# First layer norm of a conv-attention-spectral block: from token rows to channel layout

## What was changed

A product with I - 1/128 takes the mean of the 128 channels from each token, in the channel layout. ScalarE squares the result out of PSUM, a product with 1/128 puts the mean square of each token on all 128 partitions, ScalarE takes the root of that whole tile, and VectorE inverts it and multiplies the centred values out of PSUM into XN. The statistics of one token, which were one number in a row, are now a column of 128 equal ones. Two PSUM banks hold centred chunks and two hold mean squares. The fillers of rows 8 to 11 are gone.

```diff
@@ -159,6 +159,7 @@
         one_row = weights[0:1, 7]
         wqkvT = weights[:, 3:6]
         wprojT = weights[:, 6]
+        centre = weights[:, 8]
         bproj = sb("bproj", [P, 1])
         gate = sb("gate", [P, NE])
         signed_gate = sb("signed_gate", [P, NE])
...
@@ -265,35 +266,16 @@
             w_raw = scratch[:, 12 * M_COLS:12 * M_COLS + 4 * P].rearrange("p (t c) -> p t c", t=4)
             gate_in = sb("gate_in", [P, 2, NE], on=st1)
 
-            rows = wide[:, 0:2 * CH].rearrange("p (s i c) -> p s i c", s=2, i=TILES)
-            bn_ln = sb("bn_ln", [P, 2, TILES, 6], on=st1)
-            mv = sb("mv", [P, 2, TILES, 2], on=st1)
-            root = sb("root", [P, 2, TILES], on=st1)
-            rstd = sb("rstd", [P, 2, TILES], on=st1)
-            offset = sb("offset", [P, 2, TILES], on=st1)
+            squares = wide[:, 0:2 * CH].rearrange("p (s c) -> p s c", s=2)
+            spread = wide[:, 2 * CH:4 * CH].rearrange("p (s c) -> p s c", s=2)
             cstat = sb("cstat", [P, B, 2], on=st1)
             dstat = sb("dstat", [P, 6, B], on=st1)
             psW = ps("psW1", [P, 2, 2 * CH], st1)
             psM = ps("psM1", [P, 2, CH], st1)
             psX = ps("psX1", [P, 2 * CH], st1)
 
-            psR = psW[:].rearrange("p s (h i c) -> p (s h) i c", h=2, i=TILES)[:, 0:3]
-
-            BY_SCALAR = (5, 7)
-            normed_s, offset_s = sem("ln_normed_s"), sem("ln_offset_s")
-
-            def normed_by(c):
-                if c in BY_SCALAR:
-                    return normed_s, BY_SCALAR.index(c) + 1
-                return normed, sum(n not in BY_SCALAR for n in range(c + 1))
-
-
-            def columns_bank(c):
-                return psX[:, 0:CH] if c in BY_SCALAR else psW[:, 1, CH:2 * CH]
+            BANKS = 2
             LAST_UNIT = 3
-
-
-            RESTS = {8: 5, 9: 5, 10: 7, 11: 7}
 
 
             VECTOR_ZEROES = 3712
...
@@ -427,6 +409,8 @@
                                             base=1 - KROWS, pattern=[[0, 1]], channel_multiplier=1).then_inc(low_rows, 1)
                     nc.gpsimd.memset(averager[:], 1.0 / P).then_inc(consts, 1)
                     nc.gpsimd.memset(eps_col[:], EPS).then_inc(consts, 1)
+                    pool.wait_ge(consts, 5)
+                    nc.gpsimd.tensor_tensor(centre[:], ident[:], averager[:], ALU.subtract).then_inc(consts, 1)
 
                     pool.wait_ge(half_rows, 2)
                     pool.wait_ge(low_rows, 3)
...
@@ -545,7 +529,7 @@
                         for _ in range(n):
                             nc.tensor.matmul(psX[:, CH:CH + P], ident[:], averager[:], start=True, stop=True, skip_group_check=True)
 
-                    pe.wait_ge(consts, 5)
+                    pe.wait_ge(consts, 6)
                     keep_busy(9)
                     pe.wait_ge(gn_a, 1)
                     nc.tensor.matmul(psW[:, 1, CH:CH + B], gn_avg[:], dstat[:, 0], start=True, stop=True).then_inc(gmean, 1)
...
@@ -633,32 +617,25 @@
                             last.then_inc(o_mm, 1)
 
 
-                    def to_rows(c):
+                    def centre_tokens(c):
                         pe.wait_ge(o_out, 2 + 4 * LAST_UNIT + c // 2 + 1)
-                        if c >= 3:
-                            pe.wait_ge(*normed_by(c - 3))
-                        for i in range(TILES):
-                            lo = c * CH + i * P
-                            last = nc.tensor.transpose(psR[:, c % 3, i], X[:, 0, lo:lo + P], ident[:])
-                        last.then_inc(rows_mm, 1)
-
-
-                    def to_columns(c):
-                        pe.wait_ge(*normed_by(c))
-                        if c == BY_SCALAR[0]:
-                            pe.wait_ge(t_out, 16 * UNITS)
-                        elif c:
-                            pe.wait_ge(back, c - 1 if c > BY_SCALAR[0] else c)
-                        for i in range(TILES):
-                            last = nc.tensor.transpose(columns_bank(c)[:, i * P:(i + 1) * P], rows[:, c % 2, i], ident[:])
-                        last.then_inc(back_mm, 1)
+                        if c >= BANKS:
+                            pe.wait_ge(back, c - BANKS + 1)
+                        nc.tensor.matmul(psV[:, c % BANKS], centre[:], X[:, 0, c * CH:(c + 1) * CH], start=True, stop=True,
+                                         skip_group_check=True).then_inc(rows_mm, 1)
+
+                    def spread_of_tokens(c):
+                        pe.wait_ge(counted, c + 1)
+                        if c >= BANKS:
+                            pe.wait_ge(rooted, c - BANKS + 1)
+                        nc.tensor.matmul(psV[:, BANKS + c % BANKS], averager[:], squares[:, c % 2], start=True, stop=True,
+                                         skip_group_check=True).then_inc(back_mm, 1)
 
                     def norm(r):
                         if 0 <= r - 2 < NCH:
-                            to_rows(r - 2)
-                        keep_busy(RESTS.get(r, 0))
-                        if 0 <= r - 4 < NCH:
-                            to_columns(r - 4)
+                            centre_tokens(r - 2)
+                        if 0 <= r - 3 < NCH:
+                            spread_of_tokens(r - 3)
 
 
                     def unit(b, cl, another):
...
@@ -757,31 +734,23 @@
                         last.then_inc(weighed, 1)
 
 
+                    def square(c):
+                        act.wait_ge(rows_mm, c + 1)
+                        if c >= 2:
+                            act.wait_ge(back_mm, c - 1)
+                        nc.scalar.activation(squares[:, c % 2], psV[:, c % BANKS], ACT.Square).then_inc(counted, 1)
+
                     def take_root(c):
-                        act.wait_ge(found, c + 1)
+                        act.wait_ge(back_mm, c + 1)
                         if c >= 2:
-                            act.wait_ge(inverted, c - 1)
-                        nc.scalar.activation(root[:, c % 2], mv[:, c % 2, :, 1], ACT.Sqrt, bias=eps_col[:]).then_inc(rooted, 1)
-
-                    def columns_out(c):
-                        act.wait_ge(back_mm, c + 1)
-                        nc.scalar.activation(XN[:, 0, 2 + c * CH:2 + (c + 1) * CH], columns_bank(c), ACT.Copy).then_inc(back, 1)
-
-                    def normalise(c):
-                        act.wait_ge(offset_s, BY_SCALAR.index(c) + 1)
-                        act.wait_ge(back_mm, c - 1)
-                        for i in range(TILES):
-                            last = nc.scalar.activation(rows[:, c % 2, i], psR[:, c % 3, i], ACT.Identity,
-                                                        scale=rstd[:, c % 2, i:i + 1], bias=offset[:, c % 2, i:i + 1])
-                        last.then_inc(normed_s, 1)
+                            act.wait_ge(back, c - 1)
+                        nc.scalar.activation(spread[:, c % 2], psV[:, BANKS + c % BANKS], ACT.Sqrt, bias=eps_col[:]).then_inc(rooted, 1)
 
                     def norm(r):
+                        if 0 <= r - 2 < NCH:
+                            square(r - 2)
                         if 0 <= r - 3 < NCH:
                             take_root(r - 3)
-                        if 0 <= r - 5 < NCH:
-                            columns_out(r - 5)
-                        if r - 3 in BY_SCALAR:
-                            normalise(r - 3)
 
                     def unit(b, cl, another):
                         for r in range(8):
...
@@ -977,44 +946,15 @@
                         step.then_inc(wave_step, 1)
 
 
-                    def count(c):
-                        dve.wait_ge(rows_mm, c + 1)
-                        for i in range(TILES):
-                            last = nc.vector.bn_stats(bn_ln[:, c % 2, i], psR[:, c % 3, i])
-                        last.then_inc(counted, 1)
-
-                    def find(c):
-                        dve.wait_ge(counted, c + 1)
-                        if c >= 2:
-                            dve.wait_ge(rooted, c - 1)
-                        for i in range(TILES):
-                            last = nc.vector.bn_aggr(mv[:, c % 2, i], bn_ln[:, c % 2, i])
-                        last.then_inc(found, 1)
-
-                    def normalise(c):
+                    def norm(r):
+                        c = r - 4
+                        if not 0 <= c < NCH:
+                            return
                         dve.wait_ge(rooted, c + 1)
-                        if c == BY_SCALAR[1]:
-                            dve.wait_ge(normed_s, 1)
-                        nc.vector.reciprocal(rstd[:, c % 2], root[:, c % 2]).then_inc(inverted, 1)
+                        nc.vector.reciprocal(spread[:, c % 2], spread[:, c % 2]).then_inc(inverted, 1)
                         dve.wait_ge(inverted, c + 1)
-                        if c in BY_SCALAR:
-                            nc.vector.scalar_tensor_tensor(out=offset[:, c % 2], in0=mv[:, c % 2, :, 0], scalar=-1.0, in1=rstd[:, c % 2],
```

(24 more changed lines are left out.)

## The program it belongs to

```python
def _ln_t(v, eps=1e-5):                       # over the 128 channels of one token
    m = jnp.mean(v, axis=-1, keepdims=True)
    s = jnp.var(v, axis=-1, keepdims=True)
    return (v - m) / jnp.sqrt(s + eps)

x = x + _L0_conv_ref(_gn(x), w_reduce, b_reduce, w_span, b_span)   # involution: 7x7 taps, dilation 2
t = _to_tokens(x)                                                  # 4 images, 4096 tokens, 128 channels
t = t + _L1_attn_ref(_ln_t(t), w_qkv, w_proj, b_proj)              # windows of 64 tokens, 4 heads
t = t + _L1_ffn_ref(_ln_t(t), ...)                                 # spectral filters and 3 taps
```

## The kernel as it stood

| what | value |
| --- | --- |
| median of 3 runs (lowest to highest) | 481.56 us (477.77 to 484.18) |
| profiled execution, span of its slowest core | 478.8 us |
| spans of its 8 cores | 471.7 to 478.8 us |
| busy share of the span: PE, DVE, ACT, POOL | 86%, 70%, 60%, 31% |
| 126 to 140 us of the span: busy PE, DVE, ACT | 10.55, 12.38, 5.73 of 14 us |
| 140 to 153 us: busy PE, DVE, ACT | 10.03, 7.39, 6.88 of 13 us |
| granted TensorE clock from 126 to 153 us | 1.00 |

### Profiler output for the unedited kernel

How to read it: one execution, slowest core, us unless ns; L and a number is a source line. 1 busy time by engine, 2 the same in 40 slices (tenths; PEclk the granted TensorE clock), 3 DMA queues, 4 the chain that set the end, 5 groups by cost and what they waited for, 6 DMA issues and landing times.

```text
span 478.8 us, 15835 instructions; the slowest of 8 cores (471.7 to 478.8 us)
## 1 busy us (share of the span) xinstructions
PE 411.4 (86%) x6243; PEld 323.6 (68%) x6243; DVE 336.8 (70%) x558; ACT 285.1 (60%) x451; POOL 146.9 (31%) x162
## 2 busy tenths in 40 slices
PE   0578878887768889897679997999999999999987
PEld 0466766776657565565544345888888888888876
DVE  3874796877684678879867867777777777777712
ACT  0265767767535657474658925666666666666612
POOL 7139998796400561111226860000000000000000
PEclk9999989999999989899999998999999999999999
DMA  5400243433000008989894665899899999996002
GB/s 123 173 1 25 75 129 92 114 97 109 4 4 21 5 1 248 277 248 300 175 192 153 207 190 134 137 179 182 157 171 167 163 165 181 168 158 96 1 8 81
DMA packets 51832, 61.18 MB, mean 128 GB/s; under 512 B 6094, under 2 KB 44592, under 8 KB 49456
## 3 DMA queue, kind: packets, MB, share of 16 engines
q1 hardware_dynamic: 51184, 60.15, 55.7%
q10 hardware_dynamic: 576, 0.01, 0.1%
HBM read 40.23 MB, written 19.92 MB: 126 GB/s over the span
## 4 chain that ended last, share of the span: by engine, by line
PE 53%; issue 5%; ACT 5%; DVE 4%; POOL 0%; DVEq 0%; ACTq 0%; POOLq 0%
PE psZT L1701 27%; PE psS L1681 5%; PE psZT L1681 3%; PE psS L1565 2%; PE psZT L1211 2%; PE psZT L1722 2%; PE psZT L1467 2%; PE psZT L1498 1%; PE psS L1451 1%; PE psZT L1484 1%; ACT shared L1846 1%; PE psZT L1415 1%; PE psZT L1433 1%; PE psZT L1422 1%; PE psS L1623 1%
## 5 line engine op out<-in xcount | busy, mean ns | idle before, releaser
L1701 PE MATMUL psZT<-shared,M 128*128 128x256 f16 x1152 | 142.0, 274 | 0.7 <-DVE shared L2165 0.6
L1701 PEld LDWEIGHTS psZT<-shared,M 128*128 128x128 f16 x1152 | 112.7, 98 | 15.5 <-issue 1.4
L2165 DVE SCALAR_TENSOR_TENSOR shared<-psS,scales,shared 128x1024 f16<-128x1024 f32 x64 | 82.0, 1283 | 30.6 <-ACT shared L1903 30.4
L1903 ACT ACTIVATE shared<-psS,scales 128x1024 f16<-128x1024 f32 x64 | 71.1, 1114 | 44.9 <-PE psS L1681 44.9
L2165 DVE SCALAR_TENSOR_TENSOR shared<-psZT,scales,shared 128x1024 f16<-128x1024 f32 x32 | 41.1, 1284 | 14.7 <-ACT shared L1903 14.6
L1903 ACT ACTIVATE shared<-psZT,scales 128x1024 f16<-128x1024 f32 x32 | 35.7, 1114 | 20.2 <-PE psZT L1681 20.2
L743 ACT ACTIVATE win<-psX 100x512 f32<-100x512 f32 x64 | 34.8, 592 | 17.4 <-PE psX L610 17.4
L1376 POOL TENSOR_SCALAR_AFFINE_SELECT shared<-shared 64x1024 f32<-64x1024 f32 x16 | 19.4, 1211 | 77.1 <-ACT shared L1757 76.3
L610 PE MATMUL psX<-weights,strip 128*100 128x128 f32 x256 | 35.2, 280 | 4.2 <-ACT win L743 3.2
L944 DVE COPY wide<-psW 100x1024 f32<-100x1024 f32 (+1 forms) x32 | 33.7, 1085 | 6.9 <-PE psW L594 6.7
L1681 PE MATMUL psS<-filt_room,U 96*128 96x256 f16 x256 | 38.2, 272 | 0.0
(11 more groups left out here) (253 smaller groups left out, 726.0 us busy)
## 6 DMA issues: line engine op xcount, KB each, us to landing
filt<-filt_room SPq DMA_DIRECT2D x16, 768.0 KB, 7.9
filt_room<-filt SPq DMA_DIRECT2D x48, 256.0 KB, 7.1
raw<-m_raw SPq DMA_DIRECT2D x32, 256.0 KB, 2.9
filt_room<-filt SPq DMA_DIRECT2D x48, 128.0 KB, 6.3
ufreq<-shared SPq DMA_DIRECT2D x48, 128.0 KB, 2.3
U<-ufreq SPq DMA_DIRECT2D x48, 128.0 KB, 3.4
U<-ufreq SPq DMA_DIRECT2D x48, 64.0 KB, 4.0
X<-x SPq DMA_DIRECT2D x4, 512.0 KB, 11.6
```

The source lines that it names most:

```text
L1701: last = nc.tensor.matmul(psZ[:, s, 0:2 * XS], M[:, mh, q, k * P:(k + 1) * P], Y[:, s, yh, q, 2 * k:2 * k + 2].rearrange("p r x -> p (r x) ...
L1903: nc.scalar.activation(dst, src, ACT.Copy, scale=scales[:, 0:1]).then_inc(y_hi, 1)
L2165: nc.vector.scalar_tensor_tensor(out=low, in0=src, scalar=scales[:, 0:1], in1=high, op0=ALU.mult, op1=ALU.subtract).then_inc(y_lo, 1)
```

## Expected

The norm's serial chain ending the first stage was taken to bound the change: 132.3 + 36.0 + 4.9 + 4.0 = 177.2 us, 24.5 later, plus some 1 for the clock; 481.56 + 25.5 = 507 us, range 499 to 515.

## Timing with the edit

The kernel now needs 9.8% more time.

| | before | changed |
| --- | --- | --- |
| median of 6 runs (lowest to highest), us | 482.56 (477.77 to 484.64) | 532.47 (527.10 to 565.64) |
| ratio to the kernel before, 95% interval | 1 | 1.098 (1.085 to 1.111) |
| start of the second stage, median of the 8 cores of the profiled execution, us | 151.6 | 189.8 |
| from there to the end, median of the cores, us | 323.0 | 329.1 |

In four of the six runs of the changed kernel, the profiled one among them, some cores ran at a lower granted clock than the rest (the ratio goes by the other two, 527.10 and 531.60 us); in the profiled one these were cores 4 and 5, which needed 12 us more for the second stage.

A forecast was written before the change was run, and what follows sets the result against it.

The forecast's parts named there:

- The wide reciprocal takes 3.3 us: VectorE in the norm: the added 128x512 reciprocal costs 3.3 us (3.0 to 4.0), from the slope between two narrow ones.
- The rival that it runs at the pace of the multiply: VectorE's wide reciprocal takes 0.68 us, chunks get 2.6 us shorter, 486 us total; no own chance, within 2% had 0.10.
- Two banks and the program order put centring, averaging, root, reciprocal and multiply in series: Norm loop: centring waits for an earlier chunk's multiply and averaging queues behind it, so nothing overlaps; about 6.0 us per chunk.
- A product takes 0.64 us: TensorE in the norm loop: the centring and averaging products were priced at 0.64 us each.
- Some 1 us for TensorE's clock: Whole kernel: long waits may let TensorE's clock fall where fillers ran before, adding some 1 us.
- The sum of a loop: Multiply to multiply: products 0.64 and 0.64, root 0.59, reciprocal 3.3, multiply 0.68, hand-overs 0.2; about 6.0 us.
- Two chunks wait 3.4 and 1.5 us more for the involution: Norm while the last unit runs: windows, involution and an add queued in between delay two chunks, 4.9 us together.
- Chunk 0 was forecast to end at 132.3 us: Start of the norm's chain: chunk 0 follows the add at 126.25 us and ends near 132.3.
- The second stage is as long as before: After the norm: each microsecond the norm ends later reaches the kernel's end; only some 1 us added for TensorE's clock.

## Looking back

### Why the direction was right and the size wrong

The forecast was 507 us, with a range of 499 to 515, from a norm that would end 24.5 us later; the kernel took 532.47 us, and on core 3 its norm ended 36.2 us later (188.83 against 152.66). The step that failed is the price of one loop from multiply to multiply: its two products were put at 0.64 us each and the lower clock at 1 us for the whole kernel, and the two products took 3.74 us.

**Main cause of the loss.** The change replaces an inversion of 4 numbers per partition and chunk (163 ns) by one of 512 (3.35 us), and puts it in series with everything else. With the reciprocal cut to 4 of 512 columns (the inversion of the other 508 left out), all waits and orders kept, the second stage started at 157.9 us instead of 189.8, where the kernel before had 151.6: 31.9 of the 38.2 us of delay, and the kernel was only 1.0% slower than before. Of those 31.9 us, 8 x 3.17 = 25.4 are the reciprocals themselves; the rest goes with TensorE, whose products ran at the full clock there. These shares depend on what is taken away first, since all of them lie in one chain: with two orders exchanged and fillers (products whose result nobody reads) on TensorE, and the wide reciprocal kept, the second stage started at 168.1 us, which leaves 16.5 of the 38.2 us.

**"The wide reciprocal takes 3.3 us": right.** It took 3.35. Two narrow ones in the trace of before (163 and 253 ns) were enough to forecast it. The Trainium skill, in "VectorE: DVE Perf Modes", section "First, the fixed hardware budget", says that Reciprocal is an iterative divide with a repeat count of 8. This case's trace agrees in kind: 3.35 us against 0.69 for a multiply of the same size, 4.9 times as long. The rival that it runs at the pace of the multiply, 486 us, is out.

**"Two banks and the program order put centring, averaging, root, reciprocal and multiply in series": right.** With averaging issued ahead of the next centring, and the root ahead of the next square, nothing else changed, the second stage started 17.3 us earlier. That shows the part of the order. The part of the banks is read from the trace alone (TensorE waits 5.24 us for the multiply and starts centring 0.15 us behind its end); a third bank was not tried.

**"A product takes 0.64 us": wrong, the term was mis-sized.** That was the mean of one matmul record. A 128x512 f32 product is two records, and the two together take 1.10 us at the full clock. The row said so: 16 records for 8 products, and in the timeline of before "1.10 PE L1415 ... x2" for one. Centring and averaging behind each other take 1.96 us at that clock, not 1.28: 0.7 us in each of six loops. The Trainium skill, in "FP8 and Floating Point Precision", section "TensorE Precision Notes", counts four passes of the array for a true FP32 product; an estimate from that and 2.4 GHz is 4 x 512 / 2.4 = 853 ns. The trace agrees roughly: the first record of the averaging starts 0.94 us behind that of the centring (162.53 and 163.47).

**"Some 1 us for TensorE's clock": wrong, and the largest miss.** The granted clock fell to 0.50 in the stretch from 153 to 166 us, in which TensorE was busy 29% of the time, waiting for the reciprocal. Both products of a loop then took 3.74 instead of 1.96 us, and they are links of the chain: 1.8 us in each of the last three of six loops and in the first two little less, 0.6 us in the third, whose first product was at the full clock (core 3). With fillers in the waits the granted clock stayed at 1.00, the loop fell from 8.98 to 7.19 us, the second stage started 8.9 us earlier and the kernel took 515.81 us. It was known that the fillers of rows 8 to 11 go; what was missed is that the slow products would lie on the path in every chunk. The Trainium skill, in "TensorE: Matmul & The Clock Gate", section "What's actually happening", says that the default state is throttled and activity releases it, with 1.2 and 2.4 GHz as the two states; the products of 2.04 and 1.10 us agree.

**The sum of a loop.** 6.0 us forecast, 8.98 measured: 0.68 from the second record, 1.78 from the clock, 0.10 from a root of 0.69 instead of 0.59, and the rest from hand-overs.

**"Two chunks wait 3.4 and 1.5 us more for the involution": too high.** On core 3 these two loops took 10.60 and 8.95 us, 1.6 and 0.0 over the plain 8.98. In the second of them the reciprocal did wait 1.3 us for the add, from the end of its root at 152.38 to 153.67, but the products were faster in that loop. Chunk 0 was forecast to end at 132.3 us and ended at 129.48. So six loops took 55.3 us instead of the 40.9 forecast, 14.4 too many, and the start took back 2.8, which makes the 11.6 us by which the end of the norm was missed (188.83 instead of 177.2). That these two terms erred the other way was luck; the price of the plain loop alone is 17.9 us too low over six loops.

**"The second stage is as long as before": wrong by some 5 us.** On the six cores other than 4 and 5 the median was 328.0 us; on all eight cores before, it was 323.0. The length goes with TensorE's granted clock. In the first 160 us of the stage that was 0.96 to 1.00 before, and 0.92 to 0.95 on those six cores after; cores 4 and 5, at 0.80 and 0.79, needed 339.6 and 341.3 us. A core that had 1.00 there needed 319.6 us before the change (core 5) and 320.5 in the changed kernel with fillers (core 5 too), so the stage itself had not become longer. One piece is seen directly: the stage opens at the lower clock (2.04 us for its first product on core 3), and the second chunk's first product starts 5.86 us behind the first chunk's instead of 4.01. But the slow opening does not decide the length. The kernel with the two orders exchanged opened as slowly (5.68 to 6.04 us) and had a median of 323.9; the one with fillers opened with that distance at 4.00 to 4.73 us and had 328.0. What drew the clock down later in the stage stays open.

So does what is left of the whole time: 38.2 us at the start of the stage and 5.0 in it are 43.2, while the two runs behind the ratio (mean 529.35 us) are 46.8 us above the 482.56 of before. The rest lies in how much the slowest core stands out from the others.

### What to carry to other kernels

A norm in channel layout without transposes makes one statistic per token into 128 equal ones, so every operation on the statistic grows by the width of the tile: price the reciprocal and the root at the wide size first, from the slope between two narrow ones. When a chain goes round TensorE, VectorE and ScalarE with two banks, write one loop down in program order and ask which issue stands ahead of which; two exchanged orders were worth 17.3 us of the 38.2 here. And if such a loop leaves TensorE waiting, price its products at the lower clock, and count matmul records per product before using their mean.

### What the runs showed of the hardware

- A f32 reciprocal on VectorE is 4.9 times a multiply of the same 128x512 size: 3.35 against 0.69 us, the same in every run that has both.
- TensorE's granted clock fell to 0.50 in this loop with one pair of products (3.74 us) per 8.98 us, and stayed at 1.00 on core 3 between 140 and 153 us in the loop without the wide reciprocal, with one pair (1.96 us) per 4.02 us. The work of TensorE in a loop is the same; what differs is its wait behind a pair, 5.24 against 2.06 us. With the longer wait filled with products the granted clock stayed at 1.00 as well.
- The stage behind took 319.6 and 320.5 us on cores with a granted clock of 1.00 over its first 160 us, and 339.6 and 341.3 us on cores with 0.80 and 0.79.
